# Moving rotary and context work of VectorE and ScalarE between slots in a two-block transformer kernel

### What is the reference?

```python
def rope(x, cos, sin):
    x1, x2 = split(x, 2, axis=-1)
    return concatenate([x1 * cos - x2 * sin, x2 * cos + x1 * sin], axis=-1)

xn = layernorm(x)
q, k, v = split(xn @ qkv_w + qkv_b, 3, axis=-1)      # 32 heads of 16
q, k = rope(q), rope(k)
probs = softmax(q @ k.T / 4 + causal mask)
s = (probs @ v) @ out_w + out_b
g = silu((silu(xn @ W_gate.T) * (xn @ W_up.T)) @ W_down.T)
x = x + s * g
...
# second block: s by a recurrent convolution network of depth 4,
# g by ternary octonion weights of hidden width 1360; again x + s * g
```

### What was edited?

Units 6 and 7 are no longer in `COPIED`: VectorE turns them straight from PSUM (`rope_first`, three instructions) as it does units 0 and 1, and ScalarE no longer copies them. For the units that stay copied, the cosine product, the sine product and the joining stand in three slots instead of two, and the rounding, the writing to and the reading back from memory come a slot later. The transpose of a context moves from the fourth slot of its group of five (counted from its product as the first) to the second, the slot in which ScalarE copies it; ScalarE does that copy ahead of the exponential instead of behind it; and VectorE divides one slot after the transpose, behind that slot's row maxima. `deal()`, which spreads the projection chunks over the slots, reckons with the new place of the transpose.

```diff
--- before.py
+++ after.py
@@ -64,7 +64,7 @@
 
 
 
-COPIED = [u for u in sorted(QK_OF) if u >= FILL]
+COPIED = [u for u in sorted(QK_OF) if u >= FILL + IN_FRONT // KC]
 
 
 def job(u):
@@ -107,7 +107,7 @@
 
 def rope_slot(u):
 
-    return unit_slot(u) - (u == Q_UNIT[1])
+    return unit_slot(u) + (1 if u in COPIED else -1 if u == Q_UNIT[1] else 0)
 
 
 def rounded_in(s):
@@ -123,7 +123,7 @@
 
 
 def read_in(s):
-    return next((g for g in range(1, GROUPS) if (1 if g == 1 else max(PARTS * g - 5, unit_slot(K_UNIT[g // 2]) + 7)) == s), None)
+    return next((g for g in range(1, GROUPS) if (1 if g == 1 else max(PARTS * g - 5, rope_slot(K_UNIT[g // 2]) + 7)) == s), None)
 
 
 def down_in(s):
@@ -175,7 +175,7 @@
 
 def ctx_in(s):
     g, x = divmod(s - PV_FIRST, PARTS)
-    return g if 0 <= g < GROUPS and x == 3 else None
+    return g if 0 <= g < GROUPS and x == len(PV_VISITS) else None
 
 
 def deal():
@@ -1406,6 +1406,12 @@
                         act.wait_ge(tern_ready, w + 1)
                         nc.scalar.activation(tern_pos[w][:, :], F32(tern_neg[w][:, :]), ACT.Copy, scale=-1.0).then_inc(wp_ready, 1)
                 for s in range(SLOTS):
+                    if pv_copied_in(s) is not None:
+                        g = pv_copied_in(s)
+                        act.wait_ge(pv_done, GROUPS * b + g + 1)
+                        if g:
+                            act.wait_ge(turned, use(b, ("ctx", g - 1)) + 1)
+                        nc.scalar.activation(ctx_sums[:, :], ctx_ps[:, :], ACT.Copy).then_inc(ctx_copied, 1)
                     if prob_in(s):
                         g, x = prob_in(s)
                         n = GROUPS * b + g
@@ -1415,16 +1421,10 @@
                             act.wait_ge(*((combined, 2 * NT * b) if b else (tern_stored, 96)))
                         act.wait_ge(scoreT_done, TASKS * b + s - LAG + 1)
                         nc.scalar.activation(probs_T[g % 2][x][:, :, :], scoreT_ps[:, :, :], ACT.Exp, scale=0.25).then_inc(probs_ready, 1)
-                    if pv_copied_in(s) is not None:
-                        g = pv_copied_in(s)
-                        act.wait_ge(pv_done, GROUPS * b + g + 1)
-                        if g:
-                            act.wait_ge(turned, use(b, ("ctx", g - 1)) + 1)
-                        nc.scalar.activation(ctx_sums[:, :], ctx_ps[:, :], ACT.Copy).then_inc(ctx_copied, 1)
                     for u in units_after(s):
                         if u in FFN_OF:
                             ffn_tanh(b, u)
-                        else:
+                        elif u in COPIED:
                             rope_copy(b, u)
                     for u in rounded_in(s):
                         rope_hi(b, u)
@@ -1623,11 +1623,16 @@
                 nc.vector.scalar_tensor_tensor(out=by_sin[t][64:128, :], in0=ps[0:64, :], scalar=bias[0:64], in1=rope_sin[0:64, :],
                                                op0=ALU.add, op1=ALU.mult).then_inc(proj_free, 1)
 
-            def rope_times(b, u):
-
-                (t, c), r = QK_OF[u], rope_job(b, u)
+            def cos_times(b, u):
+
+                t = QK_OF[u][0]
                 dve.wait_ge(*released(b, u))
                 nc.vector.tensor_tensor(by_cos[t][:, :], by_cos[t][:, :], rope_cos[:, :], ALU.mult).then_inc(cos_ready, 1)
+
+            def sin_times(b, u):
+
+                t = QK_OF[u][0]
+                dve.wait_ge(*released(b, u))
                 nc.vector.tensor_tensor(by_sin[t][:, :], by_sin[t][:, :], rope_sin[:, :], ALU.mult).then_inc(sin_half, 1)
 
             def rope_second(b, u):
@@ -1683,13 +1688,13 @@
                                                        op0=ALU.is_lt, op1=ALU.subtract).then_inc(tern_ready, 1)
                 for u in units_after(0):
                     if u in QK_OF:
-                        rope_times(b, u)
+                        rope_first(b, u)
                         rope_second(b, u)
                 for s in range(SLOTS):
                     if score_in(s):
                         row_maxima(b, s)
-                    if ctx_in(s) is not None:
-                        g = ctx_in(s)
+                    if ctx_in(s - 1) is not None:
+                        g = ctx_in(s - 1)
                         n = use(b, ("ctx", g))
                         dve.wait_ge(turned, n + 1)
                         c3 = turn_bank(n)[:, :].rearrange("p (n c) -> p n c", c=32)
@@ -1703,12 +1708,15 @@
                                                 c3[:, :, 0:D].rearrange("p (t h) d -> p t h d", t=NT),
                                                 rinv[:, :].rearrange("p (t h) -> p t h", t=NT).unsqueeze(3).broadcast_to([P, NT, 4, D]),
                                                 ALU.mult).then_inc(turn_done(n), 1)
-                    for u in units_after(s - 2) if s > 2 else ():
-                        if u in QK_OF:
+                    for u in units_after(s - 3):
+                        if u in COPIED:
                             rope_second(b, u)
-                    for u in units_after(s - 1) if s > 1 else ():
-                        if u in QK_OF:
-                            rope_times(b, u)
+                    for u in units_after(s - 2):
+                        if u in COPIED:
+                            sin_times(b, u)
+                    for u in units_after(s - 1):
+                        if u in COPIED:
+                            cos_times(b, u)
                     for u in units_after(s):
                         if u in FFN_OF:
                             ffn_out(b, u)
```

### What did one profiled run look like?

The page is one execution under the profiler, slowest core; times in us unless marked ns, Lnnn a source line. Parts: engine busy times, 40 slices in busy tenths (PEclk is TensorE's granted clock), DMA queues, the critical chain, the costliest instruction groups (busy, mean ns, idle before and its releaser), DMA issues. The chain is left out here.

```text
span 621.5 us, 9856 instructions
## 1 busy us (share of the span) xinstructions
PE 596.5 (96%) x3368; PEld 426.3 (69%) x3368; DVE 386.8 (62%) x908; ACT 297.8 (48%) x460; POOL 391.2 (63%) x598
## 2 busy tenths in 40 slices
PE   6989998999999999899989999999999999999996
PEld 5866665666678888575646666788887666767664
DVE  5966868667326588877776673276986261516257
ACT  3644757656644624266765567345122344232432
POOL 6886956656435578768566554357988495831364
PEclk9999999999999999899989999999999999999999
DMA  8797676663423337567575664844510000000002
GB/s 294 240 304 222 175 231 172 177 165 108 138 69 83 87 101 221 174 173 224 159 221 168 177 170 138 323 129 158 183 55 1 0 2 1 0 1 1 0 35 102
DMA packets 60369, 83.63 MB, mean 135 GB/s; under 512 B 17936, under 2 KB 26768, under 8 KB 60320
## 3 DMA queue, kind: packets, MB, share of 16 engines
q1 hardware_dynamic: 57968, 75.02, 41.0%
q10 hardware_dynamic: 2352, 8.00, 3.3%
HBM read 65.17 MB, written 26.99 MB: 148 GB/s over the span
## 5 line engine op out<-in xcount | busy, mean ns | idle before, releaser
L821 POOL TENSOR_TENSOR w_lo<-raw,w_hi 128x512 fp32r<-128x512 f32 x98 | 134.9, 1382 | 64.6 <-ACT w_hi L1374 59.0
L1555 DVE CUSTOM_DVE_ANT_0 score_ps<-score_ps,causal 128x512 f32<-128x512 f32 (+3 forms) x256 | 118.7, 520 | 56.3 <-PE score_ps L1034 55.9
L1417 ACT ACTIVATE probs_T<-scoreT_ps 128x1024 f32<-128x1024 f32 x80 | 82.2, 1027 | 55.0 <-PE scoreT_ps L1043 54.1
L1004 PE MATMUL proj_ps<-xn_hi,w_hi 128*128 128x512 f32 x224 | 98.1, 438 | 2.6 <-ACT by_sin L1352 1.2
L1006 PE MATMUL proj_ps<-xn_lo,w_hi 128*128 128x512 f32 x224 | 89.5, 400 | 0.0
L1005 PE MATMUL proj_ps<-xn_hi,w_lo 128*128 128x512 f32 x224 | 89.4, 399 | 0.0
L1004 PEld LDWEIGHTS proj_ps<-xn_hi,w_hi 128*128 128x128 f32 x224 | 42.5, 190 | 29.5 <-issue 16.9
L852 POOL TENSOR_SCALAR_AFFINE_SELECT probs_T<-probs_T 128x256 f32<-128x256 f32 x128 | 54.0, 444 | 13.7 <-ACT probs_T L1417 13.5
L979 POOL TENSOR_TENSOR hsL<-hidden_T,hsH 128x256 fp32r<-128x256 f32 x44 | 38.1, 884 | 26.6 <-ACT hsH L1495 26.1
L1333 ACT ACTIVATE q_st<-one_turn_ps 2x512 fp32r<-2x512 f32 x64 | 37.5, 586 | 27.5 <-PE one_turn_ps L1020 27.1
L1006 PEld LDWEIGHTS proj_ps<-xn_lo,w_hi 128*128 128x128 f32 x224 | 42.7, 190 | 10.2
(11 more groups left out here) (314 smaller groups left out, 1363.0 us busy)
## 6 DMA issues: line engine op xcount, KB each, us to landing
raw<-w SPq DMA_DIRECT2D x98, 256.0 KB, 2.8
rows<-rows_hi SPq DMA_DIRECT2D x32, 256.0 KB, 3.6
arranged<-tern SPq DMA_DIRECT2D x96, 85.0 KB
q_st<-rows SPq DMA_DIRECT2D x32, 200.0 KB
k_st<-rows SPq DMA_DIRECT2D x32, 200.0 KB
rows<-rows_lo SPq DMA_DIRECT2D x16, 256.0 KB, 4.2
gate_w<-arranged ACTq DMA_DIRECT2D x4, 704.0 KB, 7.2
up_w<-arranged ACTq DMA_DIRECT2D x4, 704.0 KB, 8.2
```

The source lines that it names most:

```text
L821: nc.gpsimd.tensor_tensor(w_lo[n % SPLIT][:, :], raw[n % RAW][:, :], F32(w_hi[n % SPLIT][:, :]), ALU.subtract).then_inc(unit_ready, 1)
L1004: nc.tensor.matmul(acc, lh, rh, start=first, stop=False)
L1417: nc.scalar.activation(probs_T[g % 2][x][:, :, :], scoreT_ps[:, :, :], ACT.Exp, scale=0.25).then_inc(probs_ready, 1)
L1555: m = nc.vector.tensor_tensor_reduce(out=block, in0=block, in1=causal[:, S - w:], scale=1.0, scalar=-3e38, op0=ALU.add, op1=ALU.max, accum ...
```

### How long did it take before?

| | value |
|---|---|
| time, median of 3 runs | 623.9 us (622.19 to 624.15) |
| time of the profiled execution | 623.5 us |
| its span | 621.5 us |
| TensorE busy (matmul) | 596.5 us, 96% |
| VectorE busy | 386.8 us, 62% |
| ScalarE busy | 297.8 us, 48% |
| GpSimd busy | 391.2 us, 63% |
| granted TensorE clock, mean | 0.991 |

### Did it help?

Faster: a run takes 1.7% less time than it did.

The kernel after takes 613.72 us (median of 5 runs, 612.38 to 614.12) against 624.15 us (median of 5 runs, 622.19 to 625.28) for the kernel before: a ratio of 0.9833, 95% interval 0.9814 to 0.9853. The profiled executions have spans of 621.5 us before and 612.2 us after, 9.3 us apart.

What follows compares the result with a forecast made beforehand. TensorE was taken to bound the kernel, so only its idle waits could be won: 623.9 - 4.4 (row maxima) - 0.6 (ScalarE's copies) + 1 (new waits) = 619.9 us, range 615.0 to 624.5 in 8 of 10 cases.

Steps and rivals of the forecast that it cites:

- I take half of the 8.8 us as won, 4.4.: Attention slots: TensorE waits 8.8 us for VectorE's row maxima, six times, mainly about the rotary slots; 4.4 us won.
- The 1.5 us for the bank that maxima and contexts share: Attention slots: TensorE's waits for that bank, 1.5 us, listed among the short waits the change goes at.
- the 11.5 us that could be won: TensorE's waits in the attention slots: 8.8 us row maxima, 1.5 us shared bank, 1.2 us ScalarE's rotary copies.
- Half of the 1.2 us for ScalarE's copies, 0.6: Attention slots: TensorE's waits for ScalarE's rotary copies, 1.2 us; two of six units leave them, 0.6 us won.
- VectorE's idling of 20.6 us at the contexts is nearly all slack: At 16 contexts VectorE idles 20.6 us before dividing; a later division ends it, but most is slack for TensorE.
- About 1 us of new waits.: Maxima's transpose, now a slot after the context's, needs the division done: about 1 us lost.
- The danger of late key rows: Slower side: last key rows, read a slot later, miss their scores, 2 us for each of four reads; slower: 0.14.
- The passes over SBUF were priced by their means, 0.91 and 1.30 us: Rotary products on VectorE take 0.91 and 1.30 us; spread to one pass a slot, they keep row maxima less late.

### Why was the prediction wrong?

- **The main cause of the gain is the front of each sequence, and the prediction did not see it.** The front is the rotary work on query and key units 6 and 7, which VectorE does ahead of the first row maxima of a sequence. Before, VectorE stood idle there until ScalarE had copied the first of the two units (3.05 us in the first sequence, 1.63 in the second) and then needed 7.0 and 7.2 us for six passes over SBUF. TensorE waited 2.33 and 2.45 us for the maxima behind them, and its clock fell behind both waits. With these two units alone turned straight from PSUM the kernel took 616.98 us against 623.03, 6.0 of the 10.4 us by the medians (4.8 us by the ratio of 0.9923). That VectorE is late there is the cause, and not where the unit stands in its queue: with only the second unit's passes moved behind the first maxima the kernel took 622.70 against 622.15 us, the wait coming back as 2.40 us for a projection bank. Of the 2.9 us by which VectorE is through earlier in the first sequence (38.66 against 41.55), 2.2 are the earlier start without the copy and 0.7 the shorter passes; no run takes the two apart. The rows of the kernel before show 4.7 us of VectorE's idling beside the cosine product (`by_cos`), released by ScalarE: these are the two idlings (3.05 + 1.63), and the prediction did not use them.

- **"I take half of the 8.8 us as won, 4.4."** Mis-sized: all 8.8 us of TensorE's waits for row maxima went. This is the term whose reading failed: the prediction put the six waits mainly at the rotary slots, but one sat at the front of each sequence, 4.8 us together, two of 1.78 and 1.77 us at slot 21, and two of 0.2 us at slot 36. A timeline around the start of slot 1 shows the first of them.

- **The 1.5 us for the bank that maxima and contexts share.** The prediction counted them among the 11.5 us that could be won and then gave them no term, without a reason. They are gone altogether after the change, and with the contexts alone moved as well.

- **The sum counted waits alone; the step that was missing is the clock.** In the profiled run before, the granted clock fell to 0.50, that is 1.2 GHz, behind three of the waits, and TensorE then went on busy but slow. Nine useless matmuls put into the wait in slot 1 kept it at 1.00 and won 1.5 us at each front; a third place, slot 21 of the second sequence, differed by 1.5 us as well. Three falls make 4.5 us, by this estimate about half of the 9.3 us between the two spans; TensorE's busy time fell by 5.7 us (596.5 to 590.8) with the number of matmuls unchanged. It could have been read: the row of the clock in the page before has two lower digits, in the slices about 256 and 318 us, and the mean of 0.991 beside the span of 621.5 us gives an estimate of 5.6 us (0.9%) for what the clock cost.

- **Half of the 1.2 us for ScalarE's copies, 0.6, was taken as won.** Wrong: the 1.2 us stand unchanged after. They belong to units that are still copied. What the copies of the front units cost did not appear as TensorE waiting for ScalarE, but as VectorE waiting for it, one link further back.

- **VectorE's idling of 20.6 us at the contexts is nearly all slack.** Right. With the contexts alone moved the kernel took 619.45 against 623.03 us; with the rest of the change in and the contexts as before it took 613.81 us, the time of the whole change. The first of these gains, 3.6 us, and that of the spread rotary passes (3.2 us on top of the front, 616.98 to 613.81) do not add up: both relieve VectorE at slots 20 to 22, and where the rotary passes are spread the move of the contexts finds little left. No run has the front and the contexts without the spreading, so the other order is not shown.

- **"About 1 us of new waits."** Too small: the maxima's transposes wait 2.7 us in eight places for the division, and key rows are waited for 1.7 us. The danger of late key rows was put at the last groups, whose reading was said to come a slot later. That step was misread: `read_in` gives slots 1, 6, 10, 15, 20, 25 and 30 in both kernels, and only the rounding and writing of copied units move. The waits stand at the first and second groups of the first sequence (0.45 and 1.23 us). Why is open: TensorE was ready for the first at 37.89 us, as before (37.88), and with the front alone changed it reached the second at 51.70 us without waiting, sooner than the 51.98 us after the whole change.

- **The passes over SBUF were priced by their means, 0.91 and 1.30 us.** A mean hides a wide spread, though it decides little here (0.7 us of the 2.9 at the first front). Before, the sine product (`by_sin`) took 0.68 us in some places and 1.78 in others; the three passes from PSUM, each with one input in SBUF, took 0.74 to 0.76 us in every one of their 24 runs after, beside the same work of GpSimd. The Trainium skill, page "SBUF — State Buffer", section "SBUF: two separate sides", says that VectorE and GpSimd share a pair of SBUF ports which a VectorE instruction with two SBUF inputs and a GpSimd instruction that reads SBUF hold exclusively, the other blocking. The traces agree as far as they go: the sine product of 1.77 us at 38.84 has two SBUF inputs and stood beside a GpSimd subtraction of 1.60 us, both inputs in SBUF, at 38.47. No run here took GpSimd's work away to show it alone.

### What carries over to other kernels?

Before a wait is priced, ask where each of its occurrences sits, and follow it two links back: here TensorE waited for VectorE, which had waited for ScalarE. Then look at the granted clock of the stretch behind every long wait (the shortest behind which it fell here was 1.25 us, with one of 0.48 us close by), for the wait can cost 1.5 us more afterwards at an undiminished busy share. Moving an instruction in the queue of the late engine only changed which consumer waited; what helped was to let it start sooner, by dropping the copy that it waited for, and to spread its passes over more slots. Two changes that relieve the same slots need not add up.

### What did the runs show of the hardware?

In the trace of the kernel before the clock fell behind waits of 2.33, 2.45 and 1.77 us, and in another trace behind one of 1.25 us followed by 0.48; yet it is no sure thing. Slot 21 has the same wait of 1.77 or 1.78 us in both sequences of four traces: those of the kernel before, of the front alone, of the filler, and of the one unit moved behind the first maxima. The clock fell in three of these eight places and held in five. In the kernel after without the move of the contexts it fell behind the waits of 1.25 and 0.48 us in the first sequence and held behind the same two in the second. The kernel before spread over 5.4 us in 20 runs in step with its mean clock, from 0.989 to 0.996; the kernel after, at 0.998 to 0.999, over 1.7 us in 5 runs. Where the filler kept the clock up, a fall proved to be worth 1.5 us.

Matmuls that compute nothing of use, put where TensorE waited anyway, made the kernel faster by 2.9 us in the median (ratio 0.996, interval 0.9943 to 0.9977).
